# A router-scaled sign-weight feed-forward stage between two attention layers: small steps moved, logits by tile, a bank for each turned tile, first product behind three tiles

## What was changed

Turn r = 3 gets a bank for each of its four tiles. TensorE computes the logits of each tile as its low part is there, between the turns. The gate weight's split moves ahead of the third update, the low part of the scale row behind the softmax, and the steps on wqk and the first two query weights into the stage. The first product of the feed-forward follows the turn of three tiles, the fourth tile is turned behind it, and its low part is made inside the update chain. One bias addition goes ahead of the scaling of xn.

```diff
 
 
 def turned_bank(r, t):
+    if r == 3 and t >= 2:
+        return 4 + t
     return (6 if r == 1 else 0) + t % 2
 
 def transpose_tile(pe, r, ready, base, step, t):
     pe.wait_ge(s[ready], base + (t + 1) * step)
-    if t >= 2:
+    if t >= 2 and r != 3:
         if r:
             pe.wait_ge(s["xt_low"], TT * (r - 1) + t - 1)
         else:
...
     for ho in range(1, NH // NO - 1):
         for r in range(NO):
             oproj(ho * NO + r, r)
-    tiles_then_transposes(pe, lambda t: last_heads(ACC, t, owh, owl, 0), 2, 2 * TT)
-
-    pe.wait_ge(s["xt_low"], 2 * TT)
-    pe.wait_ge(s["w_low"], NKV * NU + 1)
-    for t in range(TT):
+    def logits(t):
+        pe.wait_ge(s["xt_low"], TT + t + 1)
+        if t == 0:
+            pe.wait_ge(s["w_low"], NKV * NU + 1)
+            pe.wait_ge(s["x_ready"], TT + 3)
         tok = slice(t * P, (t + 1) * P)
         for c in range(KC):
             mm = split3(bank[2][:, t * E:(t + 1) * E], xTh[:, c, tok], xTl[:, c, tok], fgh[:, c, :], fgl[:, c, :], c == 0, c == KC - 1)
-    mm.then_inc(s["f_logits"], 1)
-    pe.wait_ge(s["f_fill"], FILLS)
+        mm.then_inc(s["f_logits"], 1)
+
+    for t in range(TT + 2):
+        if t < TT:
+            last_heads(ACC, t, owh, owl, 0)
+        if t >= 4:
+            logits(t - 4)
+        if t >= 2:
+            transpose_tile(pe, 2, "ln_out", 2 * TT, 1, t - 2)
+    for t in range(2, TT):
+        logits(t)
+    pe.wait_ge(s["f_fill"], FILLS - 1)
     for t in range(TT):
         mm = nc.tensor.transpose(bank[3][0:KR, t * P:(t + 1) * P], rt3[:, t, :], ident[:])
     mm.then_inc(s["f_turned"], 1)
     pe.wait_ge(s["f_rT"], 1)
+    pe.wait_ge(s["f_fill"], FILLS)
     for t in range(TT):
         nc.tensor.matmul(bank[4 + t][:], rT[0:KR, t * P:(t + 1) * P], fs16[0:KR, 0, :], start=True, stop=True).then_inc(s["f_inscale"], 1)
 
...
         nc.tensor.matmul(bank[2 + t % 2][:], rT[0:KR, t * P:(t + 1) * P], fs16[0:KR, 1, :], start=True, stop=True).then_inc(s["f_outscale"], 1)
     out_scale(0)
     out_scale(1)
-    transposes(pe, 3, "f_y", 0)
-    for t in range(TT):
+    def feed(t):
         pe.wait_ge(s["xt_low"], 2 * TT + t + 1)
         pe.wait_ge(s["f_sign"], 1)
         tok = slice(t * P, (t + 1) * P)
...
         mm.then_inc(s["f_out"], 1)
         if t + 2 < TT:
             out_scale(t + 2)
+
+    for t in range(TT - 1):
+        transpose_tile(pe, 3, "f_y", 0, 1, t)
+    feed(0)
+    transpose_tile(pe, 3, "f_y", 0, 1, TT - 1)
+    for t in range(1, TT):
+        feed(t)
 
     transposes(pe, 4, "ln_out", 3 * TT)
     pe.wait_ge(s["xt_low"], 4 * TT)
...
         ve.scalar_tensor_tensor(out=x[:, t, :], in0=bank[ACC[t]][:], scalar=1.0 / (WS * PS), in1=x[:, t, :], op0=ALU.mult, op1=ALU.add).then_inc(s["x_ready"], 1)
     ve.memset(fs16[0:KR], 0.0).then_inc(s["f_fill"], 1)
     ve.memset(rt3, 0.0).then_inc(s["f_fill"], 1)
-    update_and_norm(ve, l0_update, 2, 2)
-
-    ve.wait_ge(s["w_high"], NKV * NU + 1)
-    ve.scalar_tensor_tensor(out=fgl, in0=fgw, scalar=WS, in1=fgh, op0=ALU.mult, op1=ALU.subtract).then_inc(s["w_low"], 1)
+    def l0_step(t):
+        if t == 2:
+            ve.wait_ge(s["w_high"], NKV * NU + 1)
+            ve.scalar_tensor_tensor(out=fgl, in0=fgw, scalar=WS, in1=fgh, op0=ALU.mult, op1=ALU.subtract).then_inc(s["w_low"], 1)
+        l0_update(t)
+    update_and_norm(ve, l0_step, 2, 2)
+
     ve.wait_ge(s["f_loaded"], 176)
-    ve.wait_ge(s["f_sign"], 4)
-    low = slice(64, 64 + E)
-    ve.scalar_tensor_tensor(out=fs16[low], in0=fscale[low], scalar=FSC, in1=fs16[low], op0=ALU.mult, op1=ALU.subtract).then_inc(s["f_fill"], 1)
-    ve.wait_ge(s["f_logits"], 1)
+    ve.tensor_tensor(wqk[:], nrm[:, 0:1], nrm[:, 1:2], ALU.mult).then_inc(s["wqk_step"], 1)
+    ve.wait_ge(s["wqk_step"], 1)
+    ve.tensor_scalar(wqk[:], wqk[:], HD ** -0.5 * QS / WS, 0.0, ALU.mult, ALU.add).then_inc(s["wqk_step"], 1)
+    ve.wait_ge(s["wqk_step"], 2)
+
+    def query_weight(n):
+        ve.wait_ge(s["q_high"], n + 1)
+        ve.scalar_tensor_tensor(out=wql[n % NQ], in0=wqr[n % NQ], scalar=WS, in1=wqh[n % NQ], op0=ALU.mult, op1=ALU.subtract).then_inc(s["q_low"], 1)
+
+    ve.wait_ge(s["f_logits"], TT)
     ve.tensor_scalar(rt, bview(2, 16, E)[:, 0:TT, :], 1.0 / WS, 0.0, ALU.mult, ALU.add).then_inc(s["f_raw"], 1)
     ve.wait_ge(s["f_raw"], 1)
     ve.tensor_reduce(rmx, rt, AX_X, ALU.max).then_inc(s["s_max"], 1)
...
     ve.tensor_tensor(rt, rt, over(rmx), ALU.mult).then_inc(s["s_norm"], 1)
     ve.wait_ge(s["s_norm"], NKV + 1)
     ve.tensor_scalar(rt16, rt, RS, 0.0, ALU.mult, ALU.add).then_inc(s["f_fill"], 1)
-    ve.wait_ge(s["f_fill"], 4)
+    ve.wait_ge(s["f_fill"], 3)
     ve.scalar_tensor_tensor(out=rt3[:, :, 32:32 + E], in0=rt, scalar=RS, in1=rt16, op0=ALU.mult, op1=ALU.subtract).then_inc(s["f_fill"], 1)
     ve.tensor_copy(rt3[:, :, 0:E], rt16).then_inc(s["f_fill"], 1)
     ve.tensor_copy(rt3[:, :, 64:64 + E], rt16).then_inc(s["f_fill"], 1)
+    ve.wait_ge(s["f_loaded"], 176)
+    ve.wait_ge(s["f_sign"], 4)
+    low = slice(64, 64 + E)
+    ve.scalar_tensor_tensor(out=fs16[low], in0=fscale[low], scalar=FSC, in1=fs16[low], op0=ALU.mult, op1=ALU.subtract).then_inc(s["f_fill"], 1)
     ve.wait_ge(s["f_turned"], 1)
     ve.tensor_copy(rT[0:KR, :], bank[3][0:KR, :]).then_inc(s["f_rT"], 1)
+
+    def bias(t):
+        ve.tensor_tensor(x[:, t, :], x[:, t, :], fbias, ALU.add).then_inc(s["f_bias"], 1)
+    bias(0)
     ve.wait_ge(s["transposed"], 3 * TT)
     for t in range(TT):
         ve.wait_ge(s["f_inscale"], t + 1)
         ve.scalar_tensor_tensor(out=xn[:, t, :], in0=bank[4 + t][:], scalar=1.0 / (RS * FSC), in1=xn[:, t, :], op0=ALU.mult, op1=ALU.mult).then_inc(s["f_y"], 1)
-    for t in range(2):
-        ve.tensor_tensor(x[:, t, :], x[:, t, :], fbias, ALU.add).then_inc(s["f_bias"], 1)
-    split_low(ve, 3)
-    for t in range(2, TT):
-        ve.tensor_tensor(x[:, t, :], x[:, t, :], fbias, ALU.add).then_inc(s["f_bias"], 1)
+    bias(1)
+    bias(2)
+    split_low_tile(ve, 3, 0)
+    split_low_tile(ve, 3, 1)
+    bias(3)
+    split_low_tile(ve, 3, 2)
+    query_weight(0)
 
     def ffn_update(t):
         ve.wait_ge(s["f_os"], t + 1)
...
         ve.wait_ge(s["f_prod"], t + 1)
         ve.wait_ge(s["f_bias"], t + 1)
         ve.tensor_tensor(x[:, t, :], x[:, t, :], fos[t % 2], ALU.add).then_inc(s["x_ready"], 1)
-    update_and_norm(ve, ffn_update, 3, 4)
-
-    ve.wait_ge(s["f_loaded"], 176)
-    ve.tensor_tensor(wqk[:], nrm[:, 0:1], nrm[:, 1:2], ALU.mult).then_inc(s["wqk_step"], 1)
-    ve.wait_ge(s["wqk_step"], 1)
-    ve.tensor_scalar(wqk[:], wqk[:], HD ** -0.5 * QS / WS, 0.0, ALU.mult, ALU.add).then_inc(s["wqk_step"], 1)
-    ve.wait_ge(s["wqk_step"], 2)
-
-    def query_weight(n):
-        ve.wait_ge(s["q_high"], n + 1)
-        ve.scalar_tensor_tensor(out=wql[n % NQ], in0=wqr[n % NQ], scalar=WS, in1=wqh[n % NQ], op0=ALU.mult, op1=ALU.subtract).then_inc(s["q_low"], 1)
+    for t in range(TT + 2):
+        if t < TT:
+            ffn_update(t)
+            norm_stats(ve, 3, t)
+        if t == 0:
+            split_low_tile(ve, 3, TT - 1)
+        if 1 <= t <= TT:
+            norm_out(ve, 3, t - 1)
+        if t == TT:
+            query_weight(1)
+        if t >= 2:
+            split_low_tile(ve, 4, t - 2)
 
     def query_low(n):
         h = qhead(n)
...
         ve.wait_ge(s["q_full"], k + 1)
         ve.tensor_reduce(rqs[:, k * B:(k + 1) * B], qd, AX_X, ALU.add).then_inc(s["q_ln"], 1)
 
-    query_weight(0)
-    query_weight(1)
     for n in range(NH):
         if n == 12:
             ve.wait_ge(s["f_loaded"], 240 + 64)
...
 
     act.wait_ge(s["f_loaded"], 176)
     nc.scalar.activation(fsg, fw, ACT.Sign).then_inc(s["f_sign"], 1)
+    nc.scalar.activation(fgh, fgw, ACT.Copy, scale=WS).then_inc(s["w_high"], 1)
     act.wait_ge(s["f_fill"], 1)
     for r in range(0, KR, 32):
         nc.scalar.activation(fs16[r:r + E], fscale[r:r + E], ACT.Copy, scale=FSC).then_inc(s["f_sign"], 1)
-    nc.scalar.activation(fgh, fgw, ACT.Copy, scale=WS).then_inc(s["w_high"], 1)
     split_high(act, 2)
     act.wait_ge(s["s_sub"], NKV + 1)
     nc.scalar.activation(rt, rt, ACT.Exp).then_inc(s["s_exp"], 1)
-    split_high(act, 3)
-    for t in range(TT):
-        act.wait_ge(s["f_outscale"], t + 1)
-        if t >= 2:
-            act.wait_ge(s["x_ready"], 2 * TT + t - 1)
-        nc.scalar.activation(fos[t % 2], bank[2 + t % 2][:], ACT.Copy, scale=1.0 / (RS * FSC)).then_inc(s["f_os"], 1)
-
-    split_high(act, 4)
 
     def query_weight(n):
         act.wait_ge(wq_loaded[n % NQ], 16 * (n // NQ) + 16)
         if n >= NQ:
             act.wait_ge(s["q_unit"], n - NQ + 1)
         nc.scalar.activation(wqh[n % NQ], wqr[n % NQ], ACT.Copy, scale=WS).then_inc(s["q_high"], 1)
+
+    query_weight(0)
+    query_weight(1)
+    for t in range(TT - 1):
+        split_high_tile(act, 3, t)
+
+    def out_scale(t):
+        act.wait_ge(s["f_outscale"], t + 1)
+        if t >= 2:
+            act.wait_ge(s["x_ready"], 2 * TT + t - 1)
```

(10 more changed lines are left out.)

## The program it belongs to

```python
def _L0_ffn_ref(x, weight, bias, gate_w, in_channel_scale, out_channel_scale):
    xf = x.reshape(-1, H)
    router_logits = xf @ gate_w.T                       # 8 experts
    routing = jax.nn.softmax(router_logits.astype(jnp.float32), axis=1)
    in_scale = routing @ in_channel_scale
    out_scale = routing @ out_channel_scale
    wb = ste_sign(weight)
    out = xf * in_scale @ wb.T * out_scale + bias
...
x = x + _L0_attn_ref(_layernorm(x, axis=-1), ...)
x = x + _L0_ffn_ref(_layernorm(x, axis=-1), ...)
x = x + _L1_xattn_ref(_layernorm(x, axis=-1), ctx_4096, ...)
```

## Baseline

| what | value |
|---|---|
| time, median of 3 runs | 1586.68 us (1585.95 to 1588.09) |
| the profiled execution | 1588.76 us, span 1586.9 us |
| TensorE busy over the span | 1502.6 us, 95% |
| VectorE, ScalarE, GpSimd busy | 67%, 57%, 30% |
| granted TensorE clock, mean | 0.974 |
| stretch 333 to 341 us | TensorE busy 8.00 of 8.00, clock 1.00 |
| stretch 341 to 353 us | TensorE busy 5.01 of 12.00, VectorE 8.29, clock 0.65 |
| stretch 353 to 362 us | TensorE busy 8.30 of 9.00, VectorE 7.24, clock 0.52 |
| stretch 362 to 375 us | TensorE busy 7.86 of 13.00, VectorE 12.22, clock 0.88 |
| stretch 375 to 385 us | TensorE busy 7.52 of 10.00, VectorE 4.02, clock 0.65 |

### Profiler output for the unedited kernel

How to read it: one execution, slowest core, us unless ns; L and a number is a source line. 1 busy time by engine, 2 the same in 40 slices (tenths; PEclk the granted TensorE clock), 3 DMA queues, 4 the chain that set the end, 5 groups by cost and what they waited for, 6 DMA issues and landing times. The chain is left out here.

```text
span 1586.9 us, 28515 instructions
## 1 busy us (share of the span) xinstructions
PE 1502.6 (95%) x11384; PEld 761.5 (48%) x11384; DVE 1062.2 (67%) x1945; ACT 903.8 (57%) x1646; POOL 473.3 (30%) x360
## 2 busy tenths in 40 slices
PE   4789998987999999999999999999999999999799
PEld 1356664443444444454545454545444444555544
DVE  6788986676656766776677677767776666645522
ACT  6567764335876665666575757565656565433311
POOL 1298880002543332333232223222322222011000
PEclk9999998988999999999999999999999999999899
DMA  9745544842323333433343334333433336501032
GB/s 338 247 133 148 155 125 133 284 124 80 94 88 94 94 77 91 100 94 74 94 100 93 75 87 101 85 81 82 106 88 74 67 94 150 168 2 42 21 101 86
DMA packets 210653, 173.24 MB, mean 109 GB/s; under 512 B 145543, under 2 KB 154152, under 8 KB 208344
## 3 DMA queue, kind: packets, MB, share of 16 engines
q1 hardware_dynamic: 209224, 171.32, 39.0%
q10 hardware_dynamic: 1296, 0.09, 0.1%
HBM read 128.08 MB, written 9.73 MB: 87 GB/s over the span
## 5 line engine op out<-in xcount | busy, mean ns | idle before, releaser
L602 PE MATMUL bank<-area 128*128 128x512 f16 (+2 forms) x1664 | 483.1, 317 | 0.0
L601 PE MATMUL bank<-area 128*128 128x512 f16 (+2 forms) x1664 | 480.7, 318 | 1.5 <-DVE area L1238 1.0
L603 PE MATMUL bank<-area 128*128 128x512 f16 (+2 forms) x1664 | 481.5, 317 | 0.0
L2160 POOL TENSOR_TENSOR area<-area 128x512 f16<-128x512 f32 x128 | 148.9, 1163 | 297.0 <-ACT area L1900 297.0
L601 PEld LDWEIGHTS bank<-area 128*128 128x128 f16 (+1 forms) x1664 | 154.2, 97 | 146.1 <-issue 15.3
L603 PEld LDWEIGHTS bank<-area 128*128 128x128 f16 (+1 forms) x1664 | 154.3, 97 | 120.9
L602 PEld LDWEIGHTS bank<-area 128*128 128x128 f16 (+1 forms) x1664 | 154.4, 98 | 113.2
L1907 ACT ACTIVATE area<-bank 128x512 f16<-128x512 f32 x128 | 76.6, 598 | 219.9 <-PE bank L603 217.7
L1427 DVE SCALAR_TENSOR_TENSOR area<-bank,area 128x512 f16<-128x512 f32 x128 | 88.5, 692 | 152.8 <-ACT area L1901 152.7
L1430 DVE SCALAR_TENSOR_TENSOR area<-bank,area 128x512 f16<-128x512 f32 x128 | 88.2, 689 | 92.2 <-ACT area L1907 92.2
L1899 ACT ACTIVATE area<-bank 128x512 f16<-128x512 f32 x128 | 79.9, 624 | 91.6 <-PE bank L603 91.6
(11 more groups left out here) (228 smaller groups left out, 2792.1 us busy)
## 6 DMA issues: line engine op xcount, KB each, us to landing
area<-in_ctx SPq DMA_DIRECT2D x16, 1024.0 KB, 8.7
xn<-in_ctxT SPq DMA_DIRECT2D x16, 1024.0 KB, 4.9
area<-in_g_q SPq DMA_DIRECT2D x33, 256.0 KB, 2.9
g_pairs<-area SPq DMA_DIRECT2D x33, 256.0 KB, 2.1
Qh<-g_pairs SPq DMA_DIRECT2D x33, 256.0 KB, 2.7
area<-in_qw_q SPq DMA_DIRECT2D x32, 256.0 KB, 2.9
area<-in_scales_q SPq DMA_DIRECT2D x32, 256.0 KB, 4.2
area<-in_qw_o SPq DMA_DIRECT2D x32, 256.0 KB, 4.0
```

The lines of the kernel that those rows point to most:

```text
L601: nc.tensor.matmul(ps, lh, rh, start=first, stop=False)
L602: nc.tensor.matmul(ps, lh, rl, start=False, stop=False)
L603: return nc.tensor.matmul(ps, ll, rh, start=False, stop=last)
L2160: pool.tensor_tensor(ksql[:, j, :], ksq[j % 2], ksqh[:, j, :], ALU.subtract).then_inc(s["q_sql"], 1)
```

## Forecast, written ahead of the run

One chain through VectorE, ScalarE and TensorE bounds the stage, TensorE the part behind. Logits and first product leave 2.05 us after the fourth low part; the end adds 0.95: about 3.0 us, so 1583.7 us, range 1582.4 to 1585.2.

## Measured

About level: a run takes 0.26% less time than it did.

| | before | after |
|---|---|---|
| time, median of 20 runs | 1586.37 us (1582.2 to 1589.9) | 1583.21 us (1578.18 to 1585.22) |
| ratio | | 0.9974, 95% interval 0.9965 to 0.9982 |
| the profiled execution's span | 1586.9 us | 1577.1 us |

The change makes the kernel faster by 0.26%, 4.1 us of before's median by the ratio, with an interval of 2.9 to 5.6 us. The two medians of the table differ by 3.2 us, inside the same interval.

What follows compares the result with a forecast made beforehand.

Steps and rivals of the forecast that it cites:

- Logits: Before the softmax: with logits per tile, only twelve small matmuls remain behind the last low part; softmax starts 1.05 us earlier.
- Scale row: Behind the softmax: its low part (1.22 us) moves into VectorE's 1.18 us wait for the turned routing, giving back 0.05 us.
- End: Before the first query product: wqk and query-weight steps move into holes, so it follows the last low part sooner; 0.95 us.
- First product: Feed-forward's first product, after three tiles' turn: first update 2.75 us earlier including 1.0 from logits, less 0.7 for fourth low part.
- The feared clock: TensorE's clock stays low through all four products and the first query unit, costing some 5 us: about 1589 us; slower 0.05.

## Afterwards

### Why the prediction came out short, and on the wrong side of 0.2%

The main cause of the measured outcome: the stage between the output projection and the first query product became 3.57 us shorter (46.05 to 42.48 us), while the part of the kernel behind it shows no relation to the stage's length (1205.6 to 1208.9 us in all traces). In the profiled pair the gain is made of three pieces. Logits computed tile by tile: 1.06 us. The steps on wqk and the query weights moved out of the end: 1.06 us. The turn of the scaled tiles (the transposes r = 3) into four banks instead of two, with the bias additions and the low parts arranged around it: 1.5 us. The scale row's move costs 0.1 us.

- **Logits.** Said: the softmax starts 1.05 us earlier, since only twelve small matmuls remain behind the last low part. It started 1.06 us earlier. With the logits of all tiles together again the stage was 43.54 us, 1.06 longer. Right.
- **Scale row.** Said: its low part, moved into a wait, gives 0.05 us of the gain back. It gave back 0.10: its 1.22 us fill a wait that is a little shorter. Right in kind.
- **End.** Said: 0.95 us, as the wqk and query-weight steps move into holes. The query product had followed the last low part by 1.12 us and follows it by 0.06 now; with the steps put back the stage was 43.49 us, 1.01 longer. Right, 0.1 us short.
- **First product: the step that failed.** Said: 1.05 us for this piece. The turn of three tiles was put at 2.8 us, the product with its wait for the update at another 2.8, and the fourth low part inside the update chain at 0.7. Measured: 1.52 us. The product started 2.56 us behind the start of the turn, the first update came 2.67 us behind that, and the low part cost 0.60. So the piece was put 0.47 us too small. Half of that is the turn: at the same half clock as before (0.50) its twelve transposes take 2.77 us as drawn, but the product's first matmul starts 0.21 us ahead of their modelled end. Another 0.13 us is the product, over which the clock was 0.74 on average instead of 0.66, and 0.10 is the low part. That VectorE would be free just ahead of the update was right: said 0.2 us, measured 0.16.
- **What the piece rests on.** The prediction carried the clock's course over from before as a constant and named it only as a danger, but what this piece is worth depends on it. With the turn in two banks, in before and in kernels that put the banks back, the stretch from the start of the scaling of xn to the second update took 11.6 to 11.8 us where the clock rose late in the product, and 10.0 to 10.8 us where it rose ahead of the product; with four banks it took 9.9 to 10.1 us, whether the clock over the product was 0.74 or 1.00. In the profiled pair VectorE's waits for the high parts and for the product fell from 1.49 to 0.17 us, 1.32 of the 1.52. With four banks, the product behind all four tiles and the full clock over the product VectorE showed no wait: its own work, 9.87 us, set the stretch.
- **What the piece was credited to.** Said: a bank per tile and the place of the product behind three tiles, not told apart. With four banks and the product behind all four tiles the stage was 42.29 us, against 42.48. Where the clock over the product was full in either order, the stretch from the scaling to the second update took 9.87 us with the product behind four tiles and 9.86 us behind three: the order is worth nothing here. The same four-tile kernel with two banks took 11.80 us in a trace in which the clock rose during the product and 10.00 in one in which it rose during the turn, so the banks are worth 1.9 us or 0.1 us. Both traces of before had the late clock.
- **Sum.** Said: 3.0 us, 0.19%, most likely within 0.2%. The stage gave 3.57 us, 0.22%, and the 20 runs of each kernel 0.26% with an interval of 0.18 to 0.35%. Most of the missing half microsecond came from the first product, 0.47 us, and 0.1 from the end. The interval reaches below 0.2%, so that the gain exceeds it is likely and not certain. That the gain of the stage would reach the end was right.
- **The feared clock.** Said: if it stayed low through all four products the change would lose. It rose during the first product at the latest in every trace, so what a longer low clock would cost was not measured.

What stays open: when the clock rises in runs without a trace, and so what the banks give on average. Over ten runs each, the kernels with the product behind four tiles had a ratio to before of 0.9981 with two banks and 0.9984 with four, which do not differ (intervals 0.9969 to 0.9994 and 0.997 to 0.9998). How far the 4.1 us of the ratio exceed the 3.57 us of the stage by chance is not settled either. The interval allows it, and the part ahead of the stage, where the work is the same, scatters by 4 us from trace to trace.

The Trainium skill, "TensorE: Matmul & The Clock Gate", section "What's actually happening", says that the array's default state is throttled and that activity releases the throttle. The trace of after agrees: the clock was 0.75 in the stage, where TensorE was busy for 30.38 of 42.48 us, and 0.99 behind it, where it was busy for 1180.87 of 1205.57 us. The same section of the Trainium skill says that one kernel can show a different number of slow matmuls from run to run. The traces agree: the kernel with the two banks put back had a clock of 0.88 over its turn in one run and 0.50 in another, and its first product, up to the first update, took 2.04 and 3.16 us.

### What to carry to other kernels

In a stage where TensorE comes out of idling and runs at half clock, a buffer that removes a wait can be worth much or nothing, by when the clock rises. With two banks TensorE stood idle for 0.7 and 1.1 us ahead of the third tile's transposes. In the trace with the 0.7 us the clock rose late, and the stretch from the scaling to the second update took 1.9 us longer than with four banks; in the other it rose early, and the stretch took 0.1 us longer. With a bank per tile the stretch took 9.9 to 10.1 us at every clock that was seen, since VectorE's own work then nearly filled it. Before a gain there is credited to an order or a buffer, take the undone kernel's trace more than once and set the granted clock of each stretch beside its time. Steps that only need inputs (weight splits, small constants) belong into the holes of a stage in which one chain decides: moving the steps on wqk and the query weights gave 1.06 us, which the rows of before had told to 0.1 us.

### What the runs showed of the hardware that was not expected

The granted clock came back at different points of the same instruction stream: with the two banks put back, 0.9 us into the turn in one run and some 2.3 us into the first product in another, for a difference of 1.8 us in the stretch from the in-scaling to the second update (10.00 against 11.80). In the five traces with four banks it rose 2.4 to 3.9 us behind the start of the turn. With two banks and no added matmuls it rose 0.9 and 1.7 us behind it in two traces and 6.4 to 6.7 us behind it in three; whether TensorE's wait ahead of the third tile is what held it back there was not tested. Matmuls that nothing reads, put into two waits of the kernel before, went with a full clock over the whole turn, in one trace; the same matmuls in the one wait of after did not raise it earlier (0.50 over the turn). So filling a wait was no sure means here. What decides it was not settled.
